# The latent attention of one stage with a head's 32 stacked rows as contracted rows, in split single-pass products

### What is the reference?

```python
def _rmsnorm(x, g):
    return x * jax.lax.rsqrt(jnp.mean(x * x, axis=-1, keepdims=True) + EPS) * g
def _mla(h, Wq, Wdkv, Wuk, Wuv, Wo):
    B, S, D = h.shape
    hd = D // HEADS
    q = (h @ Wq).reshape(B, S, HEADS, hd)
    c = h @ Wdkv
    k = (c @ Wuk).reshape(B, S, HEADS, hd)
    v = (c @ Wuv).reshape(B, S, HEADS, hd)
    scores = jnp.einsum('bqhd,bkhd->bhqk', q, k) / jnp.sqrt(jnp.asarray(hd, h.dtype))
    causal = jnp.tril(jnp.ones((S, S), bool))
    scores = jnp.where(causal, scores, jnp.asarray(-1000000000.0, h.dtype))
    a = jax.nn.softmax(scores, axis=-1)
    out = jnp.einsum('bhqk,bkhd->bqhd', a, v).reshape(B, S, D)
    return out @ Wo
x = x + _mla(_rmsnorm(x, g1), Wq, Wdkv, Wuk, Wuv, Wo)
...
```

### What was edited?

`stage_latent` gets a class of its own, `CausalHeads`. Queries, keys, latent rows and weights of the projections are kept as a high and a low fp32r part. The query and key weights come with every head's 16 columns twice, so a head's 32 rows hold its 16 columns twice; in `q_t` the second 16 rows hold the low part of the query (`q_stack`). Scores are two fp32r products, with the high and the low part of the keys, over the head's own 32 rows; the mask is added as before, over 96 rows. The probabilities are not scaled: a column of ones beside the values gives the row sums (17 columns), and the quotient is taken once for eight heads. The transposed probabilities are the stationary operand of six products and the values the moving one, so the output stands in rows and is transposed again (`turn_o`) before the output product, which contracts 256 rows in place of 512. The scores of a head take two of the four ring banks, not three. The points at which the next image's work is put between the heads move.

```diff
+class CausalHeads:
+    def __init__(self, sem, sb, pb, name, n_heads, lead, width, use, ring):
+        self.nh, self.lead, self.hw, self.use, self.ring = n_heads, lead, width, use, ring
...
+        self.prob = sb(name + "_prob", [TR, 2, NJ, S], F32)
+        self.prob_t = sb(name + "_prob_t", [TR, 2, 2 * S], F32)
...
+        self.inv_sum = sb(name + "_inv_sum", [TR, 2, NJ * n // 2], F32)
+        self.p_t = pb(f"{name}_p_t", [TR, 2 * BANK], F32)
+        self.p_o = [pb(f"{name}_p_o{i}", [TR, BANK], F32) for i in range(2)]
+        self.t0 = BANK - 5 * TR
+        self.col = [0, 3 * TR, 5 * TR]
...
+    def place(self, hd, j):
+        u = self.use(hd) + (j == 2)
+        at = TR if j == 1 else 0
+        return self.ring[u % len(self.ring)][0:TR, at:at + TR * (j + 1)]
+    def pe_scores(self, pe, b, hd, claim, q, k, mask):
+        for j in range(NJ):
+            if j != 1:
+                claim(pe, b, self.use(hd) + (j == 2))
+            to = self.place(hd, j)
+            for part in range(2):
+                pe.matmul(to, q(hd, j), k(hd, part, TR * (j + 1)), start=part == 0, stop=False)
+            pe.matmul(to[:, TR * j:TR * j + TR], mask[0], mask[1], start=False, stop=True).then_inc(self.scored.sem, 1)
+    def pe_turn(self, pe, b, hd, ident):
+        wait(pe, self.copied, b, hd)
+        for j in range(NJ):
+            wait(pe, self.exp_done, b, NJ * hd + j + 1)
+            for kt in range(j + 1):
+                at = self.t0 + self.col[kt] + TR * (j - kt)
+                mm = pe.transpose(self.p_t[:, at:at + TR], self.prob[:, hd % 2, j, TR * kt:TR * kt + TR], ident[0:TR, 0:TR])
+        mm.then_inc(self.turned.sem, 1)
+    def sums(self, half):
+        n = self.nh // 2
+        return self.p_o[half][:, 0:NJ * n * self.hw].rearrange("p (m w) -> p m w", w=self.hw)
+    def pe_values(self, pe, b, hd, v):
+        n = self.nh // 2
+        half = hd % self.nh // n
+        if hd % n == 0:
+            wait(pe, self.out_done, b, hd // n - 1)
+        wait(pe, self.copied, b, hd + 1)
+        for j in range(NJ):
+            to = self.sums(half)[:, n * j + hd % n]
+            for kt in range(j + 1):
+                at = self.col[kt] + TR * (j - kt)
+                mm = pe.matmul(to, self.prob_t[:, hd % 2, at:at + TR], v(hd, kt), start=kt == 0, stop=kt == j)
+        mm.then_inc(self.weighted.sem, 1)
...
+    def act_exps(self, act, b, hd):
+        wait(act, self.turned, b, hd - 1)
+        for j in range(NJ):
+            wait(act, self.max_done, b, NJ * hd + max(j + 1, 2))
+            act.activation(self.prob[:, hd % 2, j, 0:TR * (j + 1)], self.place(hd, j), ACT.Exp,
+                           bias=self.neg_max[:, hd % 2, j:j + 1]).then_inc(self.exp_done.sem, 1)
+    def act_copy(self, act, b, hd):
+        wait(act, self.turned, b, hd + 1)
+        wait(act, self.weighted, b, hd - 1)
+        act.activation(self.prob_t[:, hd % 2], self.p_t[:, self.t0:self.t0 + 2 * S], ACT.Copy).then_inc(self.copied.sem, 1)
...
+    def dve_max(self, dve, b, hd):
+        wait(dve, self.exp_done, b, NJ * (hd - 1))
+        for j in range(NJ):
+            wait(dve, self.scored, b, NJ * hd + max(j + 1, 2))
+            dve.tensor_reduce(self.neg_max[:, hd % 2, j:j + 1], self.place(hd, j), AX.X, ALU.max, negate=True).then_inc(self.max_done.sem, 1)
+    def dve_out(self, dve, b, hd, to):
+        n = self.nh // 2
+        if hd % n == n - 1:
+            half = hd % self.nh // n
+            wait(dve, self.weighted, b, hd + 1)
+            dve.reciprocal(self.inv_sum[:, half], self.sums(half)[:, :, self.hw - 1]).then_inc(self.inv_done.sem, 1)
+            wait(dve, self.inv_done, b, hd // n + 1)
+            dve.tensor_tensor(to(half), self.sums(half)[:, :, 0:self.hw - 1].rearrange("p (j h) d -> p j h d", j=NJ),
+                              self.inv_sum[:, half].rearrange("p (j h) -> p j h", j=NJ).unsqueeze(3)
+                              .to_broadcast([TR, NJ, n, self.hw - 1]), ALU.mult).then_inc(self.out_done.sem, 1)
...
-    wq0 = sb("lwq0", [128, KD, D], F32)
-    wuk0 = sb("lwuk0", [128, D], F32)
+    wq0 = sb("lwq0", [128, KD, 2 * D], F32)
+    wuk0 = sb("lwuk0", [128, 2 * D], F32)
...
-    wq = sb("lwq", [128, KD, NH, HP], F32)
-    wuk = sb("lwuk", [128, NH, HP], F32)
-    wuv = sb("lwuv", [128, NH, HP], F32)
-    wo = sb("lwo", [128, KE, D], F32)
-    wdkv = sb("lwdkv", [128, KD, 128], F32)
+    wdkv0 = sb("lwdkv0", [128, KD, 128], F32)
+    wq = sb("lwq", [128, 2, KD, 2 * D], F32R)
+    wuk = sb("lwuk", [128, 2, 2 * D], F32R)
+    wuv = sb("lwuv", [128, 2, D], F32R)
+    wdkv = sb("lwdkv", [128, 2, KD, 128], F32R)
+    wo = sb("lwo", [128, KD, D], F32)
...
+    q_high = sb("lq_high", [128, S], F32R)
+    q_t = sb("lq_t", [128, KE, S], F32R)
+    k_t = sb("lk_t", [128, 2, KE, S], F32R)
+    v = sb("lv", [TR, NJ, NH, HD + 1], F32)
+    o_rows = sb("lo_rows", [TR, NJ, D], F32)
+    o_t = sb("lo_t", [128, KD, S], F32)
...
-    R_AT, C_AT = 11, 12
-    q_at = {13: KE, 15: KE + 1, 16: KE + 2, 17: KE + 3}
-    k_at = {14: KE, 15: KE + 1, 16: KE + 2, 17: KE + 3}
-    v_at = {14: KE, 15: KE + 1, 16: KE + 2, 18: KE + 3}
-    O_AT, T_AT, G_AT = NH + 1, NH + 3, NH + 4
+    R_AT, C_AT = 9, 10
+    q_at = {12: KE, 13: KE + 1, 15: KE + 2, 17: KE + 3}
+    k_at = {12: KE, 14: KE + 1, 16: KE + 2, 18: KE + 3}
+    v_at = {13: 2, 18: 3}
+    W_AT, O_AT, T_AT, G_AT = NH + 1, NH + 2, NH + 4, NH + 5
...
-            def q_copies(m):
-                def copy(act, b):
-                    wait(act, q_full, b, m + 1)
-                    for i in range(4):
-                        r = slice(HP * i, HP * i + HP)
-                        ins = act.activation(q_t[r, 4 * (m % KE) + i], ring.bank(at_use("q", m))[r, 0:S], ACT.Copy, scale=HD ** -0.5)
-                    ins.then_inc(q_done.sem, 1)
-                return copy
...
+            def o_copies(act, b):
+                for k in range(KD):
+                    act.wait_ge(turned_o.sem, turned_o.now(b, k + 1))
+                    act.activation(o_t[:, k], ring.bank(at_use("w", k))[:, 0:S], ACT.Copy).then_inc(o_t_done.sem, 1)
...
+            def c_part(act, b):
+                wait(act, c_full, b, 2)
+                split_high(act, c_t[:, 0], ring.bank(at_use("c", 0))[:, 0:S]).then_inc(c_high.sem, 1)
+            def k_part(m):
+                def part(act, b):
+                    wait(act, k_full, b, m + 1)
+                    split_high(act, k_t[:, 0, m % KE], ring.bank(at_use("k", m))[:, 0:S]).then_inc(k_high.sem, 1)
+                return part
...
                     u = at_use("q", m)
                     claim(pe, b, u)
-                    m4 = 4 * (m % KE)
+                    m4 = slice(128 * (m % KE), 128 * (m % KE) + 128)
                     for k in range(KD):
-                        mm = pe.matmul(ring.bank(u)[:, 0:S], wq[:, k, m4:m4 + 4], r_t[:, k], start=k == 0, stop=k == KD - 1)
+                        mm = matmul3(pe, ring.bank(u)[:, 0:S], parts(wq, k, m4), parts(r_t, k), k == 0, k == KD - 1)
                     mm.then_inc(q_full.sem, 1)
...
+            def turn_o(pe, b):
+                for k in range(KD):
+                    wait(pe, heads.out_done, b, k + 1)
+                    u = at_use("w", k)
+                    ring.claim(pe, b, u)
+                    for j in range(NJ):
+                        mm = pe.transpose(ring.bank(u)[:, TR * j:TR * j + TR], o_rows[:, j, 128 * k:128 * k + 128], ident[0:TR, 0:TR])
+                    mm.then_inc(turned_o.sem, 1)
...
             def result(pe, b):
-                wait(pe, heads.heads_out, b, KE)
-                for j in range(NJ):
-                    u = at_use("o", j)
+                wait(pe, o_t_done, b, KD)
+                for i, tiles in enumerate(halves):
+                    u = at_use("o", i)
                     ring.claim(pe, b, u)
-                    for k in range(KE):
-                        mm = pe.matmul(ring.bank(u)[0:TR, 0:D], o_t[:, k, TR * j:TR * j + TR], wo[:, k], start=k == 0, stop=k == KE - 1)
+                    for n, j in enumerate(range(NJ)[tiles]):
+                        for k in range(KD):
+                            mm = pe.matmul(ring.bank(u)[0:TR, D * n:D * n + D], o_t[:, k, TR * j:TR * j + TR], wo[:, k],
+                                           start=k == 0, stop=k == KD - 1)
                     mm.then_inc(out_full.sem, 1)
...
                         wait(pe, k_done, b, hd // 4 + 1)
-                    return q_t[:, hd % NH, TR * j:TR * j + TR]
+                    return q_t[HP * (hd % 4):HP * (hd % 4) + HP, hd % NH // 4, TR * j:TR * j + TR]
...
-                        wait(pe, v_done, b, hd // 4 + 1)
-                    return v[:, kt, HP * (hd % NH):HP * (hd % NH) + HP]
+                    if hd % 8 == 0 and kt == 0:
+                        wait(pe, v_done, b, hd // 8 + 1)
+                    return v[:, kt, hd % NH]
...
-            keys = lambda hd, n: k_t[:, hd % NH // 4, 0:n]
...
+            def q_stack(m):
```

(99 more changed lines are left out.)

140 lines of the change are left out of this document (85 added, 55 removed).

### Where does the old version spend its time?

How to read it: one execution, slowest core, us unless ns; L and a number is a source line. 1 busy time by engine, 2 the same in 40 slices (tenths; PEclk the granted TensorE clock), 3 DMA queues, 4 the chain that set the end, 5 groups by cost and what they waited for, 6 DMA issues and landing times. The chain is left out here.

```text
span 4902.9 us, 91088 instructions
## 1 busy us (share of the span) xinstructions
PE 3978.4 (81%) x27942; PEld 3448.6 (70%) x27942; DVE 3004.0 (61%) x7805; ACT 2517.2 (51%) x7418; POOL 705.2 (14%) x845
## 2 busy tenths in 40 slices
PE   0499999999999979899999996099666416999989
PEld 0488888888888856666666664089644316999989
DVE  8577677777777755656656555066544575466556
ACT  0477777777777745555555554066322102344433
POOL 0000000000000000100100101622255205200034
PEclk9999999999999979999999998599877658999999
DMA  3700000000000000000000000255310002143433
GB/s 86 198 1 0 0 0 0 0 0 0 0 0 0 0 9 1 0 0 0 0 0 0 0 0 6 82 188 194 102 29 28 11 0 58 46 121 113 121 91 96
DMA packets 124737, 193.66 MB, mean 39 GB/s; under 512 B 20115, under 2 KB 93748, under 8 KB 123650
## 3 DMA queue, kind: packets, MB, share of 16 engines
q1 hardware_dynamic: 87618, 100.76, 6.9%
q0 software_dynamic: 35168, 91.62, 6.4%
q10 hardware_dynamic: 1888, 0.54, 0.1%
HBM read 123.64 MB, written 65.80 MB: 39 GB/s over the span
## 5 line engine op out<-in xcount | busy, mean ns | idle before, releaser
L473 ACT ACTIVATE attn_prob<-ring,attn_neg_max 96x288 f32<-96x288 f32 x777 | 377.2, 490 | 358.9 <-DVE attn_neg_max L517 357.5
L473 ACT ACTIVATE lat_prob<-lring,lat_neg_max 96x96 f32<-96x96 f32 (+2 forms) x789 | 325.3, 414 | 417.5 <-DVE lat_neg_max L517 403.5
L131 PE MATMUL lring<-lk_t,lq_t 128*96 128x96 f32 (+2 forms) x1578 | 385.9, 366 | 3.0 <-ACT lat_prob L473 1.4
L517 DVE TENSOR_REDUCE lat_neg_max<-lring 96x1 f32<-96x96 f32 (+2 forms) x789 | 262.2, 350 | 158.4 <-PE lring L420 155.8
L482 ACT ACTIVATE attn_prob<-attn_prob,attn_inv_sum 96x288 f32<-96x288 f32 x774 | 355.8, 528 | 0.2 <-DVE attn_inv_sum L524 0.2
L124 PE MATMUL ring<-k_t,q_t 128*96 128x288 f32 x777 | 264.7, 341 | 84.1 <-DVE k_t L944 65.1
L517 DVE TENSOR_REDUCE attn_neg_max<-ring 96x1 f32<-96x288 f32 x777 | 305.9, 444 | 10.6 <-PE ring L126 7.7
L449 PE MATMUL lat_p_o<-lat_prob_t,lv 96*32 96x288 f32 (+2 forms) x1566 | 309.7, 335 | 0.0
L119 DVE TENSOR_TENSOR attn_prob_t<-attn_p_t,attn_prob_t 96x864 fp32r<-96x864 f32 x258 | 270.6, 1049 | 35.1 <-ACT attn_prob_t L115 33.1
L1643 ACT ACTIVATE ex_act<-ex_p_g 128x384 f32<-128x384 f32 (+1 forms) x256 | 123.3, 482 | 272.3 <-PE ex_p_u L126 189.0
L124 PE MATMUL attn_p_o<-attn_prob_t,v 96*128 96x288 f32 x771 | 249.1, 323 | 0.0
(11 more groups left out here) (395 smaller groups left out, 12689.2 us busy)
## 6 DMA issues: line engine op xcount, KB each, us to landing
ex_raw<-in_L_ffn_ew POOLq DMA_DIRECT2D x48, 512.0 KB, 4.3
xs<-zero_rows SPq DMA_DIRECT2D x20, 640.0 KB, 8.2
ex_x<-xs SPq DMA_DIRECT2D x32, 384.0 KB, 5.8
ys<-ex_y SPq DMA_DIRECT2D x32, 384.0 KB, 2.6
ex_x<-xs SPq DMA_DIRECT2D x32, 360.0 KB, 5.3
ys<-ex_y SPq DMA_DIRECT2D x32, 360.0 KB, 4.6
sh_x<-rows SPq DMA_DIRECT2D x32, 288.0 KB, 3.9
h<-h SPq DMA_DIRECT2D x4, 1152.0 KB, 14.6
```

Of the source, the lines that this page charges most:

```text
L131: return matmul3(pe, out, lhs, rhs, start, stop) if isinstance(lhs, tuple) else pe.matmul(out, lhs, rhs, start=start, stop=stop)
L473: act.activation(self.prob[:, hd % 2, j, 0:n], self.ring[u % len(self.ring)][0:TR, 0:n], ACT.Exp, bias=self.neg_max[:, hd % 2, j:j + 1], a ...
L517: dve.tensor_reduce(self.neg_max[:, hd % 2, j:j + 1], self.ring[u % len(self.ring)][0:TR, 0:self.keys(j)], AX.X, ALU.max, negate=True).the ...
```

### What were the times without the change?

| what | value |
|---|---|
| median of 3 runs | 4897.16 us (4896.14 to 4901.82) |
| the profiled execution's own time | 4904.49 us |
| its span | 4902.9 us |
| TensorE (PE) busy | 3978.4 us (81%) |
| its weight loads (PEld) busy | 3448.6 us (70%) |
| VectorE (DVE) busy | 3004.0 us (61%) |
| ScalarE (ACT) busy | 2517.2 us (51%) |
| mean granted TensorE clock | 0.917 of full speed |
| first and last score product of the latent stage | start at 1805.6 and 3030.8 us |

### What did the forecast say?

TensorE was taken to bound the latent stage. Scores +3, output product and projections -4, latent-row wait with its slow clock -4 gave -5 us an image, -80 us over sixteen: 4815 us, range 4690 to 4910 us.

### Did it help?

Change in run time: +9.5%.

The kernel after takes 5363.18 us (median of four runs, 5361.7 to 5368.9) against 4898.65 us: 1.095 times as long, with a 95% interval of 1.0936 to 1.0964. The forecast was 4815 us; the time went the other way by 465 us.

The account below looks back on a forecast made before the run.

Parts of the forecast that it names:

- in places: Slow case, latent stage: broken stream keeps granted clock low in places, with dearer row changes; about 4960 us; slower given 0.22.
- its other condition: Slow case, heads' scores: a change of row height costs 0.2 us; with low clock in places, about 4960 us.
- a change of row height: Between score products over 32 rows and masks over 96: at least 0.11 us each, six a head making 0.66 us.
- the changed scores: A head's score products and masks in the latent stage: about 1.45 us, 0.2 us more, or 3 us an image.
- Transposes and values together: In each head of the latent stage: about even, six small products against three long ones.
- The wait for the latent rows: TensorE's 2.5 us wait per image should go, with the slower clock that follows it: 4 us saved.
- the forecast's other terms: Per image: output product and projections about 4 us less; latent-row wait and the slower clock after it 4 us less.

### Why was the prediction wrong?

The main cause: with the change TensorE works through the latent stage at a granted clock of 0.52 to 0.55, the lower of its two levels (1.2 GHz against 2.4 GHz) with rare stretches at the upper one; before, it was 0.96. A head then takes 5.24 us of TensorE's time in place of 2.93 us, and the stage 1688 us in place of 1225 us. The 463 us are the whole loss (464.5 us between the medians). That it is the clock, and not the new head's work, is shown by the changed kernel itself: in a short stretch at the upper level, from 2435 to 2440 us, the same head takes 3.05 us. The 2.19 us between the two, times 256 heads, make 561 us, an estimate that takes every head at the lower level; it is more than the whole loss.

**The step that failed.** The forecast summed full-clock durations and put the clock at nothing. One sentence said that a broken stream might keep it low "in places", at 4960 us; but those 4960 us are what its other condition gives alone, a change of row height at 0.2 us (0.75 us a head times 16, less 8 us, is 4 us an image and 64 us in all). The clock is low nearly everywhere. The rows that asked for a price were already there: before the change the clock fell at TensorE's wait of 2.7 us for the router's rows, which ends at 2197.57 us, and was back behind six transposes and three score products (columns: from and to, length, busy us of PE, PEld, DVE, ACT and POOL, the granted clock, DMA share, GB/s):

```profile
2197.50:2199.00 1.50, 1.43 (x10) 1.43 (x10) 0.02 (x1) 0.57 (x2) 1.30 (x1) 0.52 0.00 0
...
2200.00:2201.00 1.00, 1.00 (x4) 0.53 (x4) 0.35 (x1) 0.51 (x2) 0.00 (x0) 0.51 0.00 0
2201.00:2203.00 2.00, 2.00 (x19) 1.36 (x17) 1.15 (x5) 1.10 (x4) 0.00 (x0) 1.00 0.00 0
```

Whether the new stream would bring it back, and hold it, was the question, and the forecast assumed it.

**What keeps the clock down.** Four kernels give the grid. With the head before (float32 scores, values of 288 columns) the stage's clock was 0.96 with scores over 128 rows and, after the first 100 us, 0.62 to 0.69 with scores over 32 rows, 4907 and 5519 us in one set of runs. With the new head (two fp32r score passes, six value products of 17 columns) it was 0.67 to 0.76 with scores over 128 rows and 0.52 to 0.55 with 32 rows, 4800 and 5363 us; the run at 4800 us leaves out the separation of four heads, whose scores it sums. So each of the two parts of the change lowers it, and together they leave it down. Going from 128 to 32 rows costs some 560 us on the new head, and 612 us on the head before, the changes of height between scores and masks included. Which part of the new head counts, the short value products or the shorter scores, was not tried.

**Rows or changes of height.** These are not separated. With 128 row scores and only the masks cut to 32 rows, so that the height changes six times a head, the new head ran at 0.50 to 0.57 and took 5287 us, against 4800 us at 0.67 to 0.76 with full masks. With scores over 32 rows and no mask, two changes a head, it ran at 0.51 to 0.54 and took 5166 us. So four changes fewer did not raise the clock; but the cut masks are themselves products over 32 rows, and the run without masks keeps two changes, so neither is shown to act alone. On the head before, the same two edits gave clocks of 0.66 to 0.86 and 0.62 to 0.69 after the first 100 us. There the edits do not put the clock down: between 2000 and 2700 us all its falls but one stand right behind a wait of 2.0 to 2.8 us, and with masks over 32 rows the heads ran at 1.00 for 78 us until such a wait. What the edits change is that it comes back late, after 13 to 82 us in most cases, against at most 4 us in the kernel before.

**On the new head, not only a wait.** Moving the router's rows one step later took TensorE's last wait of 2.3 us away from the changed kernel, and left 5324.68 us and a clock of 0.52 to 0.57. With each head's 32 query rows alone in a frame of 128 rows, zeros elsewhere (4888.75 us), the same move left waits of at most 0.4 us and took 4807.85 us, and the clock still fell where heads ran without projections. Three added products of 384 columns over 128 rows in those steps raised the clock to 0.93 to 1.00 in all but the first 200 us of the stage and cut the time from 4807.85 to 4664.32 us, although they are pure extra work; the same products over 32 rows left it at 0.60 to 0.71, at 5061.27 us. That shows for the padded kernel that the clock is a cause of its time. In the kernel over 32 rows no amount of added work that was tried held it up: with 1920 more columns a head over 128 rows the clock was 0.52 to 0.57 and the time 5794.13 us. The time of the whole changed kernel at full clock is therefore not shown.

**The terms that held.** In that stretch at full clock the changed scores took 1.50 us, with 1.45 us forecast. The same scores over 128 rows took 0.85 us at full clock, in the run with 128 rows in all score products (4800 us), so a change of row height costs (1.50 - 0.85) / 6 = 0.11 us, as forecast from the attention stage. The Trainium skill says in TensorEngine Tiling (Array Packing), Key Properties, that "Changing tiling mode (not just tile) drains the TensorE"; the 0.11 us agree in kind, and the page gives no figure. Transposes and values together took 1.55 us, against 1.68 us before: about even, as forecast. The wait for the latent rows went, as forecast. With a full-clock head of 3.05 us and the forecast's other terms the sum would be 0.12 x 16 - 8 = -6.1 us an image, an estimate near 4800 us that no run of this kernel reached.

**What the other engines say.** VectorE fell from 0.6 to 0.3 busy and ScalarE from 0.56 to a third in the stage. That is no reserve that was won: the new head asks less of them, and they wait for TensorE's scores, which come at about half the pace.

### What carries over to other kernels?

Work that leaves TensorE can take its clock along: before a change that replaces long products over all rows by short ones, by weight loads or by products over a few rows, look at the granted clock of each stage, and ask which stretch of the new stream would bring it back after a wait. Keep contracted rows at 128, zeros included, where the product stream is all that a stage has: here zero padded queries took 4889 us and the same scores over 32 rows 5363 us. If a stage already sits at the lower clock with TensorE recorded as busy, a few useless full-row products are a quick test: they were worth 144 us where the scores ran over 128 rows, and only added their own time where they ran over 32 rows (5507 us with 768 columns a head, 5794 us with 1920, against 5363 us).

### What did the runs show of the hardware that was not expected?

The granted clock was 0.50 for tens of microseconds while TensorE was recorded as busy without a gap (5.00 of 5 us in each stretch between 2230 and 2260 us, in the run with all score products over 128 rows at 4800 us), and 0.53 to 0.55 over stretches of 200.00 busy of 200 us in the changed kernel with the router's rows one step later. The Trainium skill warns in TensorE: Matmul & The Clock Gate, Why this matters for your kernels, of idle gaps between bursts as what drops the clock; that agrees with the kernel before, whose clock fell at its waits of 2.5 and 2.7 us, but here it also fell with no gap of more than 0.4 us, with zero padded queries and the router's rows one step later.

Rows of zeros did the clock little harm: with three quarters of the query rows zero it was 0.64 to 0.74 in the stage, and 0.67 to 0.76 with all in use. And a product over 32 rows is no shorter than one over 128: at full clock the pair of 288 columns took 0.43 us until the mask that follows over 32 rows (2436.25 to 2436.68 us in the changed kernel), and 0.32 us over 128, which differ by one change of row height.
